# Attention scores: pieces of 128, 256 and 384 columns put together in PSUM banks of 512

**Profile.** How to read it: one execution, slowest core, us unless ns; L and a number is a source line. 1 busy time by engine, 2 the same in 40 slices (tenths; PEclk the granted TensorE clock), 3 DMA queues, 4 the chain that set the end, 5 groups by cost and what they waited for, 6 DMA issues and landing times. The chain is left out here.

```text
span 3715.3 us, 54481 instructions
## 1 busy us (share of the span) xinstructions
PE 3118.7 (84%) x15668; PEld 1824.3 (49%) x15669; DVE 2506.7 (67%) x4850; ACT 1658.4 (45%) x3291; POOL 1631.8 (44%) x1677
## 2 busy tenths in 40 slices
PE   6988898889779788897988989876896787997985
PEld 3333343334248543434344378554573475665564
DVE  6999899899976575784857666796246674223435
ACT  5766666666545346465555654112132232223122
POOL 3898889889856311213112155113653000001553
PEclk9999999999999879799897999997998898998997
DMA  4555455455520000000000000900343793000246
GB/s 136 142 135 136 129 137 138 126 138 139 139 54 1 16 2 2 1 2 2 2 2 1 2 1 10 254 0 21 104 148 127 187 120 46 17 11 1 77 131 212
DMA packets 358334, 283.15 MB, mean 76 GB/s; under 512 B 214138, under 2 KB 274334, under 8 KB 358080
## 3 DMA queue, kind: packets, MB, share of 16 engines
q1 hardware_dynamic: 345024, 246.54, 26.3%
q0 software_dynamic: 13056, 33.65, 2.7%
HBM read 205.80 MB, written 76.16 MB: 76 GB/s over the span
## 5 line engine op out<-in xcount | busy, mean ns | idle before, releaser
L719 POOL TENSOR_TENSOR mamba_dBu<-mamba_du,mamba_bcs 128x512 f32<-128x512 f32 x512 | 640.2, 1272 | 123.8 <-DMA mamba_bcs<-mamba_bc 76.1
L638 PE MATMUL mamba_banks<-mamba_hc,ident 128*128 128x512 f32 x1024 | 539.9, 636 | 140.4 <-DVE mamba_hc L961 140.4
L889 ACT ACTIVATE mamba_banks<-mamba_delta,mamba_a_neg 128x512 f32<-128x512 f32 x512 | 352.1, 690 | 180.1 <-DVE mamba_hc L961 169.0
L1722 DVE TENSOR_REDUCE attn_mp<-attn_banks 128x1 f32<-128x512 f32 (+3 forms) x768 | 383.4, 550 | 66.9 <-PE attn_banks L1430 46.7
L638 PEld LDWEIGHTS mamba_banks<-mamba_hc,ident 128*128 128x128 f32 x1024 | 182.0, 196 | 454.2 <-DVE mamba_hc L961 340.7
L961 DVE TENSOR_TENSOR mamba_hc<-mamba_banks,mamba_bcs 128x512 f32<-128x512 f32 x512 | 343.4, 672 | 11.4 <-PE mamba_banks L638 11.4
L954 DVE TENSOR_TENSOR_SCAN mamba_banks<-mamba_banks,mamba_dBu 128x512 f32<-128x512 f32 x256 | 312.1, 1219 | 54.1 <-ACT mamba_banks L889 36.6
L954 DVE TENSOR_TENSOR_SCAN mamba_banks<-mamba_banks,mamba_h_end,mamba_dBu 128x512 f32<-128x512 f32 x256 | 326.7, 1276 | 19.6 <-ACT mamba_banks L889 12.2
L1427 PE MATMUL attn_banks<-attn_kT,attn_qT 96*128 96x512 bf16 (+3 forms) x768 | 270.8, 372 | 12.3 <-ACT attn_kT L1611 5.0
L1442 PE MATMUL attn_banks<-attn_qT,attn_kT 98*128 98x512 bf16 (+3 forms) x768 | 245.4, 339 | 12.3 <-ACT attn_r L1630 4.8
L1130 POOL TENSOR_TENSOR ffn_hs<-ffn_h,ffn_hs 128x512 fp32r<-128x512 f32 x128 | 162.1, 1297 | 95.7 <-ACT ffn_hs L1159 95.5
(11 more groups left out here) (415 smaller groups left out, 6760.1 us busy)
## 6 DMA issues: line engine op xcount, KB each, us to landing
mamba_bcs<-mamba_bc SPq DMA_DIRECT2D x256, 512.0 KB, 4.9
moe_slots_moe<-moe_pad SPq DMA_DIRECT2D x2, 9252.0 KB, 52.6
moe_xg<-moe_slots_moe SPq DMA_DIRECT2D x144, 128.5 KB, 2.1
mix_qkv<-mixA_qkv SPq DMA_DIRECT2D x8, 1536.0 KB, 5.9
mixA_y<-moe_rows SPq DMA_DIRECT2D x16, 512.0 KB, 5.8
mix_qk<-mix_qkv SPq DMA_DIRECT2D x16, 512.0 KB, 7.6
mix_v<-mix_qkv SPq DMA_DIRECT2D x16, 256.0 KB, 7.8
mix_out<-mixB_oh SPq DMA_DIRECT2D x16, 256.0 KB, 7.5
```

The costliest lines, as they stand in the source:

```text
L638: pe.matmul(banks[:, SUMS + k % PAIR, :], c.ident[:, :], hc[:, n % RING, :], start=False, stop=True, skip_group_check=True).then_inc(sem(" ...
L719: pool.tensor_tensor(dBu[:, n % RING, :], du[:, v, k, :], bcs[:, i_of(n) % 4, 0, :], ALU.mult)\
L889: act.activation(banks[:, n % RING, :], delta[:, v, k, :], ACT.Exp, scale=a_neg[:, k, st:st + 1])\
L1722: dve.tensor_reduce(mp[:, qt // GT, j, qt % GT, at // 512:at // 512 + 1], banks[:, item % SLOTS, 0:size], AX.X, ALU.max).then_inc(sem("rin ...
```

**Timings so far.**

| what | value |
|---|---|
| median of three runs | 3724.09 us (3718.77 to 3726.44) |
| the profiled execution, its own time | 3716.98 us |
| its span in the profile | 3715.3 us |
| TensorE, matmuls busy | 3118.7 us, 84% of the span |
| VectorE busy | 2506.7 us, 67% |
| ScalarE busy | 1658.4 us, 45% |
| GpSimd busy | 1631.8 us, 44% |
| instructions of the row maxima from score banks (L1722) | 768, 383.4 us busy |
| instructions of the exponentials (L1630) | 768, 256 into each `probs` buffer |
| first and last scores of the query kind (L1427) | 1321.1 us and 2115.1 us |
| first and last scores of the key kind (L1442) | 1344.5 us and 2141.6 us |

**Reference program.**

```python
def _L0_attn_b_ref(query, wq, wk, wv, wo, Aq, Bq, Av, Bv):      # query (4, 1024, 256)
    q = query @ wq + query @ Aq @ Bq * LORA_SCALE
    k = query @ wk
    v = query @ wv + query @ Av @ Bv * LORA_SCALE
    q, k, v = (split(q), split(k), split(v))                    # (B, 16 heads, T, 16)
    q, k = apply_rope(q, sin, cos), apply_rope(k, sin, cos)
    scores = jnp.einsum('bhqd,bhkd->bhqk', q, k) / jnp.sqrt(jnp.float32(dh))
    causal = jnp.triu(jnp.ones((T, T), dtype=bool), k=1)
    scores = jnp.where(causal[None, None], jnp.float32(-1000000000.0), scores)
    attn = jax.nn.softmax(scores, axis=-1)
    out = jnp.einsum('bhqk,bhkd->bhqd', attn, v)
    return out.transpose(0, 2, 1, 3).reshape(B, T, D) @ wo
```

**Change tried.** Pieces of different steps of the same head, 384 and 128 columns, or of two heads, 256 and 256, share one bank, so that every bank is full. A quad has 10 steps, eight of four banks and two of two banks: 36 banks of each kind, where it had 48 of 512 columns or fewer. The matmuls, their operands and their columns stay as they were; a packed bank is filled by two of them (and the one or two that add the mask), and is read by one instruction of VectorE (two or four maxima at once) or ScalarE (always 512 columns). The table of partial maxima is laid out anew (16 for each head and half), and the mask of GpSimd covers eight blocks of 128 columns in the 384 and 128 steps.

```diff
-STEPS = tuple((kt, max(kt * P, half * 512), (half + 1) * 512 - max(kt * P, half * 512))
-              for half in range(2) for kt in range((half + 1) * GT))
-CHUNKS = tuple((qt, at, min(512, (qt + 1) * P - at)) for qt in range(Q_TILES) for at in range(0, (qt + 1) * P, 512))
-PER = len(STEPS)
+
+
+
+
+KEY_STEPS = (((0, 0, 512),), ((3, 384, 128), (1, 128, 384)), ((2, 256, 256),),
+             *(((kt, 512, 512),) for kt in range(GT + 1)), ((7, 896, 128), (5, 640, 384)), ((6, 768, 256),))
+QUERY_STEPS = (((3, 0, 512),), ((0, 0, 128), (2, 0, 384)), ((1, 0, 256),),
+               *(((qt, 0, 512),) for qt in range(GT, 2 * GT)), ((7, 512, 512),), ((4, 512, 128), (6, 512, 384)), ((5, 512, 256),))
+PART_AT = (12, 3, 8, 0, 9, 7, 12, 13, 3, 8)
+PARTS_OF = 16
+EARLY = 3
+PER = len(KEY_STEPS)
+BANKS_OF = tuple(HG // 2 if pieces[0][2] == 256 else HG for pieces in KEY_STEPS)
+PER_BANKS = sum(BANKS_OF)
...
-        mp = s.sb("mp", [P, 2, HG, GT, 2])
+        mp = s.sb("mp", [P, 2, HG, PARTS_OF])
...
+        def banks_of(step):
+
+            return BANKS_OF[step % PER]
+
+        def bank_at(step):
+
+            return step // PER * PER_BANKS + sum(BANKS_OF[:step % PER])
+
+        def held(pieces, step, i):
+
+            if pieces[0][2] == 256:
+                return tuple((step // PER * HG + 2 * i + e, t, at, size, e * size) for e in range(2) for t, at, size in pieces)
+            h = step // PER * HG + i
+            return tuple((h, t, at, size, sum(p[2] for p in pieces[:e])) for e, (t, at, size) in enumerate(pieces))
...
-                if step + LEAD < KSTEPS:
+                if step + LEAD < KSTEPS and j < banks_of(step + LEAD):
...
-                def scores_q(b, m, j):
-
-                    at_ring = slot(b, ("chunk", m, j))
-                    h = m // PER * HG + j
-                    qt, at, size = CHUNKS[m % PER]
-                    diag = at + size == (qt + 1) * P
-                    mm = pe.matmul(banks[:, at_ring, 0:size], qT[0:KS, qt // GT, h, qt % GT * P:(qt % GT + 1) * P],
-                                   kT[0:KS, h, at:at + size], start=True, stop=not diag, skip_group_check=True)
-                    if diag:
-                        mm = pe.matmul(banks[:, at_ring, size - P:size], causal[:, 2, :], causal[:, 0, :],
-                                       start=False, stop=True, skip_group_check=True)
+                def scores_q(b, m, i):
+
+                    at_ring = slot(b, ("chunk", m, i))
+                    for h, qt, at, size, to in held(QUERY_STEPS[m % PER], m, i):
+                        diag = at + size == (qt + 1) * P
+                        mm = pe.matmul(banks[:, at_ring, to:to + size], qT[0:KS, qt // GT, h, qt % GT * P:(qt % GT + 1) * P],
+                                       kT[0:KS, h, at:at + size], start=True, stop=not diag, skip_group_check=True)
+                        if diag:
+                            mm = pe.matmul(banks[:, at_ring, to + size - P:to + size], causal[:, 2, :], causal[:, 0, :],
+                                           start=False, stop=True, skip_group_check=True)
                     mm.then_inc(sem("ring_filled"), 1)
 
-                def scores_k(b, step, j):
+                def scores_k(b, step, i):
 
                     n, first, _ = block_of(step)
-                    h = step // PER * HG + j
-                    kt, at, size = STEPS[step % PER]
-                    if first and j == 0:
+                    if first and i == 0:
                         pe.wait_ge(sem("m_loaded"), (b * BLOCKS + n) * 16 + 16 + START["m_loaded"])
-                    pe.wait_ge(sem("exp_ready"), b * (KSTEPS * HG) + step * HG + j + 1)
-                    pe.matmul(banks[:, SLOTS + (step * HG + j) % SLOTS, 0:size], kT[:, h, kt * P:(kt + 1) * P],
-                              qT[:, n % 2, h, at - n % 2 * 512:at - n % 2 * 512 + size], start=True, stop=True).then_inc(sem("st_filled"), 1)
+                    pe.wait_ge(sem("exp_ready"), b * (QUADS * PER_BANKS) + bank_at(step) + i + 1)
+                    for h, kt, at, size, to in held(KEY_STEPS[step % PER], step, i):
+                        mm = pe.matmul(banks[:, SLOTS + (bank_at(step) + i) % SLOTS, to:to + size], kT[:, h, kt * P:(kt + 1) * P],
+                                       qT[:, n % 2, h, at - n % 2 * 512:at - n % 2 * 512 + size], start=True, stop=True)
+                    mm.then_inc(sem("st_filled"), 1)
 
                 def values(b, step):
 
                     n, first, last = block_of(step)
                     half, q = n % 2, n // 2
-                    kt, at, size = STEPS[step % PER]
-                    pe.wait_ge(sem("exp_ready"), b * (KSTEPS * HG) + step * HG + HG + START["exp_ready"])
+                    pe.wait_ge(sem("exp_ready"), b * (QUADS * PER_BANKS) + bank_at(step + 1) + START["exp_ready"])
                     if on_diagonal(step):
-                        pe.wait_ge(sem("masked"), b * (QUADS * Q_TILES) + masked(step) + 1)
+                        pe.wait_ge(sem("masked"), b * masked(KSTEPS) + masked(step) + 1)
                     if first:
                         pe.wait_ge(sem("vh_ready"), b * QUADS + q + 1 + START["vh_ready"])
                         pe.wait_ge(sem("ov_ready"), b * BLOCKS + n + 1)
-                    for j in range(HG):
-                        mm = pe.matmul(banks[j * VP:(j + 1) * VP, 6 + half, at - half * 512:at - half * 512 + size],
-                                       vh[:, q % 2, j, kt, :], probs[step % 3][:, j, 0:size], start=first, stop=last,
-                                       skip_group_check=True)
+                    pieces = KEY_STEPS[step % PER]
+                    for e in range(len(pieces)):
+                        for i in range(banks_of(step)):
+                            for h, kt, at, size, to in held(pieces, step, i):
+                                if kt == pieces[e][0]:
+                                    j = h % HG
+                                    mm = pe.matmul(banks[j * VP:(j + 1) * VP, 6 + half, at - half * 512:at - half * 512 + size],
+                                                   vh[:, q % 2, j, kt, :], probs[step % 3][:, i, to:to + size], start=first, stop=last,
+                                                   skip_group_check=True)
                     mm.then_inc(sem("pv_done"), 1)
...
-                        block = probs[step % 3][:, :, 0:P]
-                        pool.wait_ge(sem("exp_ready"), b * (KSTEPS * HG) + step * HG + HG + START["exp_ready"])
+                        pool.wait_ge(sem("exp_ready"), b * (QUADS * PER_BANKS) + bank_at(step + 1) + START["exp_ready"])
                         pool.sem_inc(sem("parts_seen"), 1)
-                        pool.affine_select(block, block, [[0, HG], [1, P]], ALU.is_ge, 0.0, base=0, channel_multiplier=-1)\
+                        size = KEY_STEPS[step % PER][0][2]
+                        if size == 512:
+                            block, sets = probs[step % 3][:, :, 0:P], [[0, HG]]
+                        elif size == 256:
+                            block, sets = probs[step % 3][:, 0:2, :].rearrange("p i (e n) -> p i e n", e=2)[:, :, :, 0:P], [[0, 2], [0, 2]]
+                        else:
+                            block, sets = probs[step % 3][:, :, 0:2 * P].rearrange("p j (e n) -> p j e n", e=2), [[0, HG], [0, 2]]
+                        pool.affine_select(block, block, sets + [[1, P]], ALU.is_ge, 0.0, base=0, channel_multiplier=-1)\
                             .then_inc(sem("masked"), 1)
...
-                def exps(b, step, j):
-
-                    size = STEPS[step % PER][2]
-                    act.wait_ge(sem("st_filled"), b * (KSTEPS * HG) + step * HG + j + 1)
-                    if j == 0:
+                def exps(b, step, i):
+
+                    act.wait_ge(sem("st_filled"), b * (QUADS * PER_BANKS) + bank_at(step) + i + 1)
+                    if i == 0:
                         act.wait_ge(sem("pv_done"), b * KSTEPS + step - 2 + START["pv_done"])
-                    act.activation(probs[step % 3][:, j, 0:size], banks[:, SLOTS + (step * HG + j) % SLOTS, 0:size], ACT.Exp, scale=AD ** -0.5)\
+                    act.activation(probs[step % 3][:, i, :], banks[:, SLOTS + (bank_at(step) + i) % SLOTS, :], ACT.Exp, scale=AD ** -0.5)\
                        .then_inc(sem("exp_ready"), 1)
...
-                def chunk_max(b, m, j):
-
-                    qt, at, size = CHUNKS[m % PER]
-                    item = AT["chunk", m, j]
+                def chunk_max(b, m, i):
+
+                    pieces = QUERY_STEPS[m % PER]
+                    half, to = pieces[0][0] // GT, PART_AT[m % PER]
+                    item = AT["chunk", m, i]
+                    bank = banks[:, item % SLOTS, :]
                     dve.wait_ge(sem("ring_filled"), b * RING + item + 1)
-                    dve.tensor_reduce(mp[:, qt // GT, j, qt % GT, at // 512:at // 512 + 1], banks[:, item % SLOTS, 0:size], AX.X,
```

(43 more changed lines are left out.)

**Predicted.** VectorE was taken to pace the first stretch, TensorE the middle three, TensorE with ScalarE the last. Gains of 1.9 + 3.6 + 1.5 = 7.0 us a sequence, 28 over four, gave 3696 us from 3724, range 3670 to 3714.

**Outcome.** New time over old: 0.9858, so faster.

The changed kernel takes 3668.15 us, the median of four runs (3665.86 to 3670.25), against 3721.43 us for the kernel before on the same chip: 0.9858 of the time, with a 95% interval of 0.9845 to 0.987, or 53 us less. The profiled execution took 3665.86 us, its span 3664.1 us. TensorE is busy 3084.1 us, VectorE 2485.3 us, ScalarE 1636.9 us.

A forecast was written before the change was run, and what follows sets the result against it.

The forecast's parts named there:

- The first stretch, query scores alone: Heads' first stretch, VectorE busy 18.97 of 20 us: 12 fewer calls a quad give back nearly all of 1.9 us.
- The three middle stretches: Heads' stretches with both kinds of scores, TensorE setting the pace: estimated gain 1.2 us each, 3.6 together.
- the larger row for the score banks: VectorE's banks not yet free: TensorE's stops, 20.4 us over the 150 us of heads, most hidden behind matmuls still draining.
- The last stretch, key scores alone: Heads' last stretch, where TensorE and ScalarE pass work back and forth: perhaps 1.5 us gained.
- A saved call is worth 0.16 us on either engine: Fixed cost per VectorE row maximum or ScalarE exponential, some 0.16 us; twelve fewer calls are 1.9 us a quad.
- The strongest way to a slower kernel: Two-bank steps stop TensorE and ScalarE, 32 us; 192 packed row maxima run slower, 19 us: 3747 us; slower had 0.06.

**Why the prediction had the direction right and half of the size.**

The change made the kernel 53 us faster, 3668.2 us against 3721.4; 28 us less had been forecast, 3696 us, with 3670 as the lower end. The main cause of the outcome is not the saved calls, 6.7 us, but the schedule in the twelve stretches with both kinds of scores (390.4 us before, 354.2 after, so 36 of the 53 us): TensorE waits less there for VectorE, by some 17 us, and its clock rises sooner, some 6 us. (With short row maxima the difference of a second or third such stretch falls from 2.2 or 2.6 us to 0.68, and that of a first one at full clock from 2.8 to 2.0: 4 x 1.5 + 4 x 1.9 + 4 x 0.8 = 17 us.) The first stretches give 6 us, the last ones 10.

No single part of the change does it. In the twelve stretches the new order of the pieces gives 13 us, ten steps instead of twelve 10, packed banks 10 (6 of them by the clock) and the saved calls 3. With the new order alone the fourth sequence lost the full clock that it had, and with ten steps it had it again, so some 2 us of the second part belong to the first.

Five kernels make a ladder, with the time of all heads of the four sequences from the traces; each has one more part of the change. Outside the heads nothing was changed, yet the profiled executions of the five differ there by up to 11 us, so the medians step by 11, 8, 26 and 8 us where the heads step by 14, 12, 20 and 7:

| kernel | heads, us | step, us | median, us |
|---|---|---|---|
| before | 598.7 | | 3721 |
| its query pieces reordered, so that pieces of like width meet and narrow ones come ahead of the block maxima | 585.0 | -13.7 | 3709.9 |
| 10 steps, every piece in a bank of its own | 572.8 | -12.2 | 3702.0 |
| packed banks, still two calls on each packed one | 552.4 | -20.4 | 3675.8 |
| one call on each bank: the changed kernel | 545.7 | -6.7 | 3668.2 |

Point by point:

- *The first stretch, query scores alone, gives 1.9 us a sequence, since VectorE paces it.* It gave 1.4 to 1.7 us (23.4 to 21.8), with VectorE busy 96% of it before and after. The place and nearly the size were right. The reason was half right, and the size in part luck: with two calls put back on each packed bank it takes 22.45 us, so calls are 0.6 us; with the query pieces in banks of their own it takes 24.0 us, since VectorE also waits for its banks.
- *The three middle stretches give 1.2 us each, as the waits for banks are mostly hidden.* This is the step that failed. Measured in the second sequence they gave 4.7, 2.2 and 2.6 us, 9.5 where 3.6 was forecast. With row maxima over 128 columns only, a middle stretch is 29.99 us in the kernel before and 29.31 in the changed one. So before the change the full row maxima cost TensorE 2.1 us of 32.1, and after it 0.6 of 29.9. The list of waits has its part in plain rows: TensorE's waits at the transpose of the block maxima, 10.8 us a sequence before and 4.3 after. Only the larger row for the score banks had been priced, 20.4 us, and it fell just to 16.6. The order of the pieces explains most of it: reordering alone took the middle stretches from 32.1 to 30.8 us and the waits at the transpose to 2.5 us, and left the row for the score banks at 20.4. The forecast treated the change as fewer calls on the same schedule and did not look at what runs beside what: in the kernel before, full query banks stood beside key pieces of 128 columns just ahead of the block maximum, so that VectorE was three banks, 1.87 us, behind when TensorE needed it.
- *TensorE's clock was not in the sum.* In three of the four sequences of the kernel before the granted clock was 0.50 to 0.55 over the first 8 us of the first stretch with both kinds; that stretch took 33.4 to 33.9 us there, 31.45 in the sequence in which it was 0.91, and 31.4 in all four when TensorE was given more work ahead of it. The changed kernel is at 1.00 from the start of that stretch in all four. That is 2.0 to 2.5 us in three sequences, some 6 of the 53 us. It comes with the packed query banks: with them, and two calls on each, the clock is at 1.00 in all four and the stretch takes 29.2 us; with the same steps and calls but a bank for every piece it is 0.52 to 0.57 in three, which take 31.2 to 31.5 us, and 0.90 in one, which takes 29.2. The change of clock is the whole step there. The Trainium skill's page "TensorE: Matmul & The Clock Gate" (Part 1, What's actually happening) says that the lower clock is the default and that activity releases it; the runs agree, since the added matmuls alone brought the full clock into this stretch. The added work itself cost more than that, 8.2 us in the heads against 6.7 won, and the kernel took 3728.6 us.
- *The last stretch, key scores alone, gives 1.5 us.* It gave 2.6 us (28.68 to 26.06). By the ladder 0.6 comes with the order (the last block maximum falls into it), 0.7 with the 10 steps, 0.9 with the packed banks and 0.4 with the calls. It is not ScalarE's time for columns: with exponentials over 128 columns the two kernels still differ by 2.8 us. Nor is it mostly its calls: 12 at 0.05 us are 0.6 us.
- *A saved call is worth 0.16 us on either engine.* This term was mis-sized. It came from busy time over count at two widths, but the records of two calls in a row overlap by some 0.08 us. From start to start a row maximum takes 0.60 us at 512 columns and 0.20 at 128 where VectorE has not to wait, so 0.065 us is fixed, and an exponential 0.48 and 0.16, so 0.05. Putting the calls back on the packed banks cost 0.05 us each in the first stretch, and 6.7 us for all calls of the heads together. The Trainium skill's page "VectorE: DVE Perf Modes" (the section on the TRN2 errata) gives a fixed 120 cycles at 0.96 GHz, 0.125 us, for an instruction that reads PSUM. The 0.16 us of busy over count lies near it; the 0.065 us from start to start is half of it, and lies near the 0.05 us that a call put back costs, so the measurement decides.
- *The strongest way to a slower kernel, a stop at each two-bank step and slower row maxima with several outputs, 3747 us.* Neither came. The two-bank steps take 2.22 us in the middle stretches, and they stay at 2.22 us with short row maxima and with short exponentials, so neither reader stops TensorE there; and the maxima with several outputs take 680 and 684 ns against 678.

What stays open: why 0.68 us remains between the kernels with short row maxima in a second or third stretch with both kinds, and 2.0 us in a first one, some 13 us in all. Twelve groups of values products instead of ten did not slow the changed kernel (29.59 us against 29.89), so the number of groups is not it. How the gain of the new order splits between like widths side by side and narrow pieces ahead of the block maxima is open too, since one run changed both. Nor do the runs say what in a bank of its own costs the last stretch 0.9 us; the hand-over of each bank between TensorE and ScalarE is the likeliest, but it was only argued.

**What to carry to other kernels.**

Where one in-order engine feeds two readers through short rings, look at what each reader has before it in every step, not at sums over a stretch: pieces of like width should meet, and a reduction that the feeder waits for should come behind narrow pieces, not behind three full banks. Reordering a table, which did both, gave 1.3 us a stretch with the same instructions. Take the price of a call from start to start in a run of calls, not from busy time over count. Price every row of the list of waits in which the feeding engine stands, the small ones at rare instructions too, and read the granted clock of the stretch behind one in which TensorE waits for another engine.

**What the runs showed that was not expected.**

- Two row maxima of 128 and 384 columns take 0.66 us from start to start and one of 512 takes 0.60, where the fixed part read from busy time over count had been 0.16 us. It makes no difference whether the two are in one bank or in two, if the second bank is filled in time.
- GpSimd's mask over 1,024 elements takes 1101 ns and over 512 it takes 638, so a mask of twice the size costs 1.7 times as much. By the list of waits TensorE stands 1.4 us for GpSimd in the second sequence after the change and 0.6 before, so it hardly reaches the path.

```profile
L1615 POOL TENSOR_SCALAR_AFFINE_SELECT attn_r<-attn_r 128x1024 f32<-128x1024 f32 x3 | 3.3, 1101 | 6.0 <-ACT attn_r L1663 6.0
...
L1615 POOL TENSOR_SCALAR_AFFINE_SELECT attn_r<-attn_r 128x512 f32<-128x512 f32 x5 | 3.2, 638 | 31.1 <-ACT attn_r L1663 31.1
```

- In the run with a bank for every piece, TensorE's granted clock was 0.50 through the whole first stretch, though it is busy there 22.95 of 24.00 us by the modelled ends, and the stretch took 24.0 us:

```profile
1323.60:1347.60 24.00, 22.95 (x81) 6.75 (x82) 22.93 (x51) 0.00 (x0) 0.00 (x0) 0.50 0.00 1
1542.70:1566.70 24.00, 22.95 (x82) 6.78 (x82) 22.95 (x51) 0.00 (x0) 0.00 (x0) 0.50 0.01 1
```
